# A transformer block in one kernel: VectorE masks both heads, ScalarE copies turned probabilities before the last exponentials and scales the odd head's rows

### What is the reference?

```
scores = einsum('bhqd,bhkd->bhqk', query, key) * SCALE     # 4 sequences, 16 heads, 512 x 512
scores = where(tril(ones), scores, -inf)
probs  = softmax(scores, axis=-1)
attn   = einsum('bhqk,bhkd->bhqd', probs, v)
x = layernorm(x + attn @ o_w.T)
x = layernorm(x + two quantised linears of x)
x = layernorm(x + experts(x), weighed by a router)
```

### What does the change do?

The mask is added on VectorE in all steps. In even steps ScalarE makes the exponentials of the first two groups, copies three of the four turned tiles, then makes the exponentials of the last group. In odd steps ScalarE scales the rows by the inverse sums, after its rotary copies and before its copy of the query. The first layer norm takes its inverse root by ScalarE's square root, a reciprocal and one Newton round in place of an integer estimate and three rounds, and row statistics of the third sequence move behind the last step. A piece of the router's work moves by one slot.

```diff
                     nc.tensor.matmul(out, qr[:, h, tile], g.kr_hi[:, keys], start=False, stop=False)
-                    last = nc.tensor.matmul(out, qr[:, h, tile], g.kr_lo[:, keys], start=False, stop=h == 1)
-                    if h == 0:
-                        last = nc.tensor.matmul(out[:, q * P:n], g.ident_b[:], g.mask[:], start=False, stop=True)
+                    last = nc.tensor.matmul(out, qr[:, h, tile], g.kr_lo[:, keys], start=False, stop=True)
...
+            def normalise(j):
+                act.wait_ge(inv_ready, j + 1)
+                for q in range(QB):
+                    row = probs_at(1, q, 0, SEEN[q])
+                    last = nc.scalar.activation(row, row, ACT.Copy, scale=row_inv[:, 1, q:q + 1])
+                last.then_inc(probs_ready, 1)
...
-                    softmax(j, s % 2, first and s < 2)
-                    if back:
-                        turn(j - 1, (s - 1) % 2, (0, 1, 2))
+                    if back and s % 2 == 0:
+                        softmax(j, 0, first and s < 2, range(NG - 1))
+                        turn(j - 1, 1, (0, 1))
+                        softmax(j, 0, first and s < 2, range(NG - 1, NG))
+                        turn(j - 1, 1, (2,))
+                    else:
+                        softmax(j, s % 2, first and s < 2, range(NG))
+                        if back:
+                            turn(j - 1, (s - 1) % 2, (0, 1, 2))
                     rounded = [(i, use) for i, use in enumerate(uses) if use[0] in ("rope", "query")]
                     for i, (kind, a) in reversed(rounded) if first and s == 1 else rounded:
+                        if kind == "query" and s % 2:
+                            normalise(j)
                         front_one(kind, p, a, index + i)
...
-            mix(B * NP - 1)
+            mix(B * NP - 1, (0,))
+            act.wait_ge(g.under_root, QB * B + 1)
+            nc.scalar.activation(g.norm[2][:, 0:PAIR * QB], g.norm[3][:, 0:PAIR * QB], ACT.Sqrt).then_inc(g.root_ready, 1)
+            mix(B * NP - 1, (1,))
...
                     dve.wait_ge(score_mm, NG * j + i + 1)
-                    if h:
-                        diagonal = score[i][:, DIAGONALS[i]].rearrange("p (q k) -> p q k", k=P)
-                        nc.vector.tensor_tensor(diagonal, diagonal,
-                                                g.mask[:].unsqueeze(1).to_broadcast([P, len(group), P]),
-                                                ALU.add).then_inc(masked, 1)
-                        dve.wait_ge(masked, NG * pairs_before + i + 1)
+                    diagonal = score[i][:, DIAGONALS[i]].rearrange("p (q k) -> p q k", k=P)
+                    nc.vector.tensor_tensor(diagonal, diagonal,
+                                            g.mask[:].unsqueeze(1).to_broadcast([P, len(group), P]),
+                                            ALU.add).then_inc(masked, 1)
+                    dve.wait_ge(masked, NG * j + i + 1)
...
                 nc.vector.reciprocal(row_inv[:, h, :], row_sum[:, h, :]).then_inc(inv_ready, 1)
+                if h:
+                    return
...
-                            add(n, b, (2, 3), range(QB) if last and s > 1 else ())
+                            add(n, b, (2, 3), range(QB) if last and s in (3, 5) else ())
...
             turn(NS * NP - 1, 1, (0, 1, 2))
-            norm_factors(nc, g.links, first_part, PAIR * QB, range(1))
-            mix(B * NP - 1)
-            norm_factors(nc, g.links, first_part, PAIR * QB, range(1, 3))
+            norm_variance(nc, g.links, first_part, PAIR * QB).then_inc(g.under_root, 1)
+            sums(B * NP - 2, B - 2, (0,))
+            mix(B * NP - 1, (0,))
+            dve.wait_ge(g.root_ready, 2 * B + 1)
+            norm_inverse(nc, g.links, first_part)
+            mix(B * NP - 1, (1,))
             norm_shift(nc, g.shift[:, 0:PAIR * QB], first_part).then_inc(g.factors_ready, 1)
+            sums(B * NP - 2, B - 2, (1, 2, 3))
...
+def norm_inverse(nc, chain, space):
+
+    _, _, inv, variance, spare, _ = space
+    chain.link(nc.vector.reciprocal(inv[:], inv[:]))
+    better_root(nc, chain, variance[:], inv[:], spare[:])
```

More of the change, by code:

```diff
@@ L806, in front_one, with softmax @@
                     nc.scalar.activation(qr[64:P, 1, :], rot[64:P, :], ACT.Copy).then_inc(rope_hi, 1)
-            def softmax(j, h, first_two):
-                if not first_two:
+            def softmax(j, h, first_two, groups):
+                if not first_two and groups[0] == 0:
                     act.wait_ge(turn_mm, 3 * (j - 1))
-                for i, group in enumerate(GROUPS):
+                for i in groups:
+                    group = GROUPS[i]
                     act.wait_ge(max_ready, NG * j + i + 1)
@@ L823, in turn, with mix @@
                     last.then_inc(turn_hi, 1)
-            def mix(n):
-                for half in range(2):
+            def mix(n, halves=range(2)):
+                for half in halves:
                     act.wait_ge(mix_mm, 2 * n + half + 1)
@@ L835, in pair @@
                     index = FRONT * p + front_index(s, last)
-                    softmax(j, s % 2, first and s < 2)
-                    if back:
-                        turn(j - 1, (s - 1) % 2, (0, 1, 2))
+                    if back and s % 2 == 0:
[7 more added lines that the diff above has]
+                            turn(j - 1, (s - 1) % 2, (0, 1, 2))
                     rounded = [(i, use) for i, use in enumerate(uses) if use[0] in ("rope", "query")]
                     for i, (kind, a) in reversed(rounded) if first and s == 1 else rounded:
+                        if kind == "query" and s % 2:
+                            normalise(j)
                         front_one(kind, p, a, index + i)
+                    if last and s == NS - 1:
+                        normalise(j)
                     if back and s % 2 == 0:
@@ L880, in front_one, with maxima @@
                                             ALU.subtract).then_inc(q_ready, 1)
-            def maxima(j, h, pairs_before):
+            def maxima(j, h):
                 for i, group in enumerate(GROUPS):
                     dve.wait_ge(score_mm, NG * j + i + 1)
-                    if h:
-                        diagonal = score[i][:, DIAGONALS[i]].rearrange("p (q k) -> p q k", k=P)
-                        nc.vector.tensor_tensor(diagonal, diagonal,
-                                                g.mask[:].unsqueeze(1).to_broadcast([P, len(group), P]),
-                                                ALU.add).then_inc(masked, 1)
-                        dve.wait_ge(masked, NG * pairs_before + i + 1)
+                    diagonal = score[i][:, DIAGONALS[i]].rearrange("p (q k) -> p q k", k=P)
[3 more added lines that the diff above has]
+                    dve.wait_ge(masked, NG * j + i + 1)
                     for q in group:
@@ L926, in add, with sums @@
                 if complete:
-                    for t in complete:
-                        dve.wait_ge(out_added, QB * n + t + 1)
-                        last = nc.vector.bn_stats(g.stats[:, b * QB + t, :], g.res[:, b * QB + t, :])
+                    last = sums(n, b, complete)
                     if b == PAIR - 1 and tiles[-1] == QB - 1:
                         g.links.link(last)
+            def sums(n, b, tiles):
+                for t in tiles:
+                    dve.wait_ge(out_added, QB * n + t + 1)
+                    last = nc.vector.bn_stats(g.stats[:, b * QB + t, :], g.res[:, b * QB + t, :])
+                return last
             first_part = norm_part(g.norm, 0, PAIR * QB)
@@ L949, in use @@
                                     front_one(kind, p, a, index + i)
-                    maxima(j, s % 2, B * p + s // 2)
+                    maxima(j, s % 2)
                     if s % 2 == 0:
@@ L1036, in norm_factors, with norm_variance @@
     inverse_root(nc, chain, variance[:], inv[:], t0[:], rounds)
+def norm_variance(nc, chain, space, n):
+    stats, mean_var, _, variance, _, carry = space
+    nc.vector.memset(carry[:, 1:2], 0.0)
+    for t in range(n):
+        last = nc.vector.bn_aggr(mean_var[:, t, :], stats[:, t, :])
+    chain.link(last)
+    return nc.vector.tensor_scalar(variance[:], mean_var[:, :, 1], LN_EPS, None, ALU.add)
+def norm_inverse(nc, chain, space):
+    _, _, inv, variance, spare, _ = space
+    chain.link(nc.vector.reciprocal(inv[:], inv[:]))
+    better_root(nc, chain, variance[:], inv[:], spare[:])
 def better_root(nc, chain, x, y, t):
@@ L1117, in first_quant_phase @@
         ratio_ready, root_ready = g.under_root, g.root_ready
-        RATIOS, ROOTS = QB * B, 2 * B
+        RATIOS, ROOTS = QB * B + 1, 2 * B + 1
         factors_ready, normed_act = g.factors_ready, g.normed_act
@@ L1165, in read_turns @@
                                              bias=round_bias[:, 1:2]).then_inc(turn_read[side][u], 1)
-                act.wait_ge(ratio_ready, RATIOS + i + 1)
+                act.wait_ge(ratio_ready, RATIOS + 2 * i + 1)
```

(20 more changed lines are left out.)

### What does the profiler show before the change?

The page is one execution under the profiler, slowest core; times in us unless marked ns, Lnnn a source line. Parts: engine busy times, 40 slices in busy tenths (PEclk is TensorE's granted clock), DMA queues, the critical chain, the costliest instruction groups (busy, mean ns, idle before and its releaser), DMA issues.

```text
span 2052.7 us, 26977 instructions
## 1 busy us (share of the span) xinstructions
PE 1974.6 (96%) x9625; PEld 1624.2 (79%) x9632; DVE 1338.7 (65%) x2813; ACT 823.3 (40%) x1768; POOL 681.5 (33%) x550
## 2 busy tenths in 40 slices
PE   8899999999999999966899999999999999999997
PEld 7678888888888888854688788878888788888786
DVE  6768787777777777889773445534357754555455
ACT  5444444444444444436442132412334433333332
POOL 2222222222222222212341133223304677666762
PEclk9999999999999999987999999999999999999999
DMA  6000000000000000020211222021202111111101
GB/s 218 14 15 14 15 13 14 13 14 13 14 13 14 13 14 14 21 103 1 93 62 21 83 72 73 11 72 62 72 21 83 42 35 48 41 62 62 62 21 41
DMA packets 63962, 86.61 MB, mean 42 GB/s; under 512 B 16128, under 2 KB 28288, under 8 KB 63872
## 3 DMA queue, kind: packets, MB, share of 16 engines
q1 hardware_dynamic: 50560, 82.27, 11.6%
q10 hardware_dynamic: 13312, 3.15, 0.8%
HBM read 78.07 MB, written 4.19 MB: 40 GB/s over the span
## 4 chain that ended last, share of the span: by engine, by line
PE 47%; DVE 3%; ACT 1%; issue 0%; DMA 0%; ACTq 0%; DVEq 0%
PE ring_bank L91 13%; PE ring_bank L93 13%; PE ring_bank L92 13%; PE side_bank L91 2%; PE side_bank L92 2%; PE side_bank L93 2%; PE side_bank L1665 0%; DVE late_amax L2132 0%; DMA late_quantised_t<-late_quantised_rows 0%; PE side_bank L1719 0%; PE side_bank L1710 0%; DVE ring_bank L2312 0%; DVE h_lo L2314 0%; ACT h_hi L1993 0%; PE side_bank L1650 0%
## 5 line engine op out<-in xcount | busy, mean ns | idle before, releaser
L989 POOL TENSOR_TENSOR qrot_swapped<-qrot_swapped,sin 128x512 f32<-128x512 f32 x31 | 40.2, 1296 | 565.3 <-DVE qrot_swapped L876 565.3
L814 ACT ACTIVATE probs<-score_bank,neg_max 128x512 f32<-128x512 f32 (+3 forms) x256 | 132.7, 525 | 236.9 <-DVE neg_max L893 236.7
L91 PE MATMUL ring_bank<-hi_down,h_hi 128*128 128x512 f32 x512 | 201.5, 394 | 5.0 <-DVE h_lo L2314 5.0
L93 PE MATMUL ring_bank<-hi_down,h_lo 128*128 128x512 f32 x512 | 200.6, 392 | 0.0
L2355 DVE SCALAR_TENSOR_TENSOR res<-ring_bank,weight,res 128x512 f32<-128x512 f32 x128 | 92.1, 747 | 163.6 <-PE ring_bank L93 163.5
L2483 POOL TENSOR_TENSOR lo_gate<-raw_gate,hi_gate 128x512 fp32r<-128x512 f32 x36 | 46.6, 1295 | 379.2 <-ACT hi_gate L1894 377.1
L2312 DVE TENSOR_TENSOR ring_bank<-ring_bank,silu 128x512 f32<-128x512 f32 x72 | 50.2, 697 | 161.3 <-ACT silu L1989 161.0
L91 PE MATMUL ring_bank<-xt_hi,hi_gate 128*128 128x512 f32 x372 | 148.9, 400 | 1.4 <-DVE xt_lo L2228 1.4
L93 PE MATMUL ring_bank<-xt_hi,lo_gate 128*128 128x512 f32 x372 | 145.1, 390 | 0.0
L92 PE MATMUL ring_bank<-xt_lo,hi_gate 128*128 128x512 f32 x372 | 145.1, 390 | 0.0
L893 DVE TENSOR_REDUCE neg_max<-score_bank 128x1 f32<-128x512 f32 (+3 forms) x256 | 118.2, 488 | 32.7 <-PE score_bank L704 29.1
(11 more groups left out here) (482 smaller groups left out, 5700.6 us busy)
## 6 DMA issues: line engine op xcount, KB each, us to landing
raw_gate<-in_w_g SPq DMA_DIRECT2D x16, 1024.0 KB, 5.2
raw_up<-in_w_u SPq DMA_DIRECT2D x16, 1024.0 KB, 7.6
raw_down<-in_w_d SPq DMA_DIRECT2D x16, 1024.0 KB, 5.1
res<-in_x SPq DMA_DIRECT2D x4, 1024.0 KB, 8.9
raw_o<-in_w_o_t SPq DMA_DIRECT2D x8, 512.0 KB, 3.9
out_y<-res SPq DMA_DIRECT2D x8, 512.0 KB, 2.9
x_t<-in_x_t SPq DMA_DIRECT2D x3, 1024.0 KB, 6.2
raw_q<-in_wq_nope SPq DMA_DIRECT2D x8, 384.0 KB, 3.3
```

The lines of the kernel that those rows point to most:

```text
L91: nc.tensor.matmul(out, w_hi, x_hi, start=start, stop=False)
L93: return nc.tensor.matmul(out, w_lo, x_hi, start=False, stop=stop)
L814: last = nc.scalar.activation(probs_at(h, q, 0, SEEN[q]), score_at(q), ACT.Exp, bias=neg_max[:, h, q:q + 1], accum_out=row_sum[:, h, q:q + 1])
L989: nc.gpsimd.tensor_tensor(rot_swapped[:], rot_swapped[:], g.sin[:], ALU.mult).then_inc(rope_swapped, 1)
```

### How long did it take before?

| | |
|---|---|
| median of 3 runs | 2056.72 us (2056.42 to 2058.91) |
| profiled execution, its own time | 2054.52 us |
| its span | 2052.7 us |
| busy over the span | TensorE 96%, VectorE 65%, ScalarE 40%, GpSimd 33% |
| 130 to 900 us, attention | TensorE busy 762.05 of 770 us, VectorE 600.90, ScalarE 343.39; granted clock 1.00 |
| the query's low part on VectorE (L879) | 0.69 us each |
| three copies of turned probabilities in a run on ScalarE (L822) | 1.15 us |
| the four row scalings on VectorE (L902), in an odd and in an even step | 2.31 us, 1.27 us |
| the adding of the mask on VectorE (L888), three in an odd step | 0.29, 0.43, 0.29 us |
| TensorE waits for a low part of the probabilities behind the last step, at 886.95 us | 2.75 us |

### What happened to the run time?

Run time went up by 0.81%.

| | before | after |
|---|---|---|
| median, this comparison | 2057.23 us (4 runs) | 2073.24 us (2072.07 to 2074.16, 4 runs) |
| ratio | | 1.0081, 95% interval 1.007 to 1.0093 |
| span of the profiled execution | 2052.7 us | 2070.2 us |
| VectorE, ScalarE busy | 1338.7, 823.3 us | 1298.2, 881.8 us |

The change made the kernel 16 us slower. The forecast was 2067 us. The work on VectorE fell by 40 us and that on ScalarE rose by 58 us; neither number is the loss.

The account below looks back on a forecast made before the run. TensorE was taken to bound attention, busy almost without a gap at full clock. The sum was 2056.7 - 12.8 + 14.4 + 11 - 2.5, about 2067 us, with a range of 2046 to 2078 us.

Parts of the forecast that it names:

- Taking out the mask matmuls: Scores of even attention steps: removing these matmuls is worth 0.40 us in each of 32 even steps, 12.8 us in all.
- The even steps would give it back: Even steps: transposes wait for the last exponential and start at about 6.35 us, so nothing is gained; 14.4 us added.
- ScalarE's new order: Even steps: two exponentials run to about 4.7 us, three copies to about 5.8, the last exponential ends at 6.3.
- The row scalings on ScalarE: Odd steps: scalings of 2.0 us (1.7 to 2.3) delay the query's low part; TensorE waits 0.35 us in 31 steps, 11 us.
- Behind attention: After attention: moved statistics take about 2 us out of TensorE's 2.75 us wait, fewer Newton links half a microsecond more.
- the half microsecond of the Newton operations: Behind attention: fewer Newton links give half a microsecond, on top of about 2 us from the moved statistics.

### Why was the prediction right in direction and low in size?

The kernel became 16 us slower, 2073.24 against 2057.23 us. The main cause is two prices, each larger than what its part saved. The mask on VectorE in even steps costs more than the mask matmuls did: moved alone, it made the kernel 8.2 us slower (2064.4 against 2056.2 us), while leaving the mask out of those steps made it 9.6 us faster. The row scalings in front of the query's copy on ScalarE cost 11.6 us: with them put back on VectorE, and the rest of the change kept, the kernel took 2061.66 instead of 2073.24 us. The edits behind attention gave at most 3.9 us back. Below, the steps of a pair of heads are counted from 0 to 7, the even ones for the first head.

- Taking out the mask matmuls would be worth 0.40 us in each of 32 even steps, 12.8 us. The direction held, and the scores of an even step did fall from 3.35 to 2.94 us. With the mask left out of the even steps they won 9.0 us in sum: 0.36 to 0.39 us in steps 0, 2 and 4 of a pair, but 0.20 us in step 6, where VectorE comes late and the scores are not what it waits for.
- The even steps would give it back: TensorE's transposes of key tile 2 would wait for the last exponential and start 6.35 us into the step. In the step that was looked at this is what happened: 6.33 us, after 6.31 before, with the wait at the last exponential. What failed is the multiplication by 32, as if all even steps were alike. The forecast put the waits at 14.4 us, so 1.6 us net for the even steps; they lost 11.5 us, 7.5 of it in step 6. Step 6 lost 0.74 us in a pair of the loop, because VectorE splits rotary weights before its first mask, which then stood 1.1 us late; with the split moved behind, step 6 fell by 0.60 us (and step 7 rose by 1.1, so the kernel got slower, 2077.1 us). In the last pair four row statistics stand there and ahead of step 4, which lost 0.82 us; in step 6 the wait was 1.88 us, and TensorE then ran for four microseconds at a granted clock of 0.57: 2.3 us in that step. While the mask was on TensorE, a late VectorE delayed the maxima only, and TensorE waited for the low parts of the turned probabilities 4.0 us in three waits in the whole kernel. The 0.09 to 0.24 us that steps 0, 2 and 4 lost in the loop were not followed to a wait each and stay open.
- ScalarE's new order, three copies ahead of the last exponential, was taken as the cause of the wait. It decides only where the wait stands: with the mask moved but the order as before, TensorE waited 15.2 us for the low parts; with both, 14.9 us for the last exponential; the even steps were 8.1 and 8.4 us above before.
- The row scalings on ScalarE would hold up the query's copy and its low part, so that TensorE waits 0.35 us in 31 odd steps, 11 us. The mechanism held, the size was high: the scalings took 1.83 us and not the estimated 2.0, and an odd step of the loop lost 0.21 to 0.27 us, 7.9 us in all. In the loop's trace the next matmul started 0.41 us behind the one before it, where 0.23 is the distance without a wait. 1.05 us of the 7.9 are in the first odd step: the wait for the query's low part grew there from 2.1 to 2.5 us, and an idle time of TensorE behind it, for which the trace names no cause, from 0.8 to 2.0. But the scalings had a second price outside the odd steps that the forecast did not have: put back, they also freed 3.1 us in the even steps. 1.7 us of that is in the last pair's step 6, where the wait was nearly the same (1.76 against 1.88 us) but no fall of the clock followed; so that part may be chance in the clock as much as the scalings' doing, and wasn't separated.
- Behind attention the forecast had 2.5 us less, 2 from the moved row statistics and 0.5 from fewer Newton operations. Alone, this part gave 2055.1 against 2056.2 us, with an interval that reaches from no gain to 3.9 us. The wait for the low parts fell by 1.95 us as forecast; the table load of the square root, 1.28 us between the two copies of the mix, was left out of the forecast and lengthened the next wait from 1.4 to 2.0 us. No run shows the half microsecond of the Newton operations by itself.

In sum, the steps grew by 11.5 + 7.9, 19.4 us, and what follows the last step gave 2 us back, which leaves the 17.5 us by which the span grew. The forecast's misses were 9.9 us too little in the even steps and 3 too much in the odd ones; that they have opposite signs brought the total nearer to the measured one, and that is luck.

### What carries over to other kernels?

Work taken from the engine that bounds is gained only as far as the chain that feeds it gets no longer: a mask of 0.29 to 0.43 us on the engine that makes the maxima, three in a step, outweighed four matmuls worth 0.40 us together. When a step is repeated, price the change in each kind of step, above all in the one where the engine that gets the work is already late. And an engine that is busy less than half of the time, as ScalarE is here, can have no room at the one place where a copy that the next matmuls need stands behind the new work.

### What did the runs show of the hardware?

- A loop with fewer VectorE instructions was slower here, by more than the moved work explains. With only the row scalings moved off VectorE, five of six iterations of the loop began with VectorE idle for about 3.3 and 2.2 us without a cause in the semaphores, and 24 more instruction packets were moved; the kernel took 2100.3 us, where the odd steps explain 7.5 of the 44 us. The rest is in the five steps behind the jumps: TensorE waited 19.2 us there, and behind the first wait its granted clock was 0.50 from 300 to 304 us. In the whole change, where VectorE's body is longer again by the 12 masks of the even steps, this was gone. That it is a fetch of instructions is inferred, and which length or position brings it about was not tried.
- The length of a wait of TensorE alone did not tell whether the clock fell behind it. Behind 1.88 us the granted clock was 0.57 over four microseconds, with 0.50, the lower level of 1.2 of 2.4 GHz, inside them; behind 1.76 us in the same step, with the row scalings back on VectorE, it was 1.00. The wait of 2.0 us at the end of the mix was followed by 0.57 in the whole change, by 0.60 with the scalings back and by 1.00 with the layer norm edits alone. The kernel before had a wait of 2.75 us, and 1.00 behind it.
- A table load of ScalarE took 1.28 us, and the next function began 0.01 us behind it.
